# The second pass of a routed feed-forward block: accumulating output tiles chosen by a table, and one root and one reciprocal shared by two norms

## The diff under test

Which tiles are whole is no longer the even ones but those of a table of 13 tiles, so that 10 tiles accumulate (0, 1, 2, 5, 6, 9, 11, 12, 14, 15). The deviation (a root on ScalarE) and its reciprocal (on VectorE) of a tile's inner norm are computed together with those of the outer norm of the tile two before: 25 roots and 25 reciprocals of up to two columns in place of 46 and 46 of one. The moments, deviations and reciprocals are laid out so that the pairs lie side by side. The lags of the second pass are new on TensorE, ScalarE and VectorE.

```diff
--- before.py
+++ after.py
@@ -116,6 +116,8 @@
     STAGED_EARLY = 10
     FILL = 1 << 20
     TABLE = 32
+    BEHIND = 2
+    WHOLE = (3, 4, 7, 8, 10, 13, 16, 17, 18, 19, 20, 21, 22)
     assert C == P and T % CHUNK == 0 and H == HC * P
 
     xt_dram = x.rearrange("b t c -> (b t) c").rearrange("(n p) c -> p n c", p=P)
@@ -240,9 +242,9 @@
         xT = sb("xT", [P, 2, P])
         hT = sb("hT", [P, 3, H])
         st2 = sb("st2", [P, 2, SLOT_TILES, 6])
-        mv2 = sb("mv2", [P, 2, SLOT_TILES, 2])
-        sd = sb("sd", [P, 2, SLOT_TILES])
-        rs2 = sb("rs2", [P, 2, SLOT_TILES])
+        mv2 = sb("mv2", [P, SLOT_TILES + BEHIND, 2, 2])
+        sd = sb("sd", [P, SLOT_TILES + BEHIND, 2])
+        rs2 = sb("rs2", [P, SLOT_TILES + BEHIND, 2])
         shift = sb("shift", [P, SLOT_TILES])
         ln_eps = sb("ln_eps", [P, 1])
 
@@ -339,8 +341,8 @@
         s_res = sem("residual_sum")
         s_st2 = [sem("inner_stats"), sem("outer_stats")]
         s_mv2 = [sem("inner_moments"), sem("outer_moments")]
-        s_sd = [sem("inner_deviation"), sem("outer_deviation")]
-        s_rs2 = [sem("inner_rstd"), sem("outer_rstd")]
+        s_sd = sem("deviations")
+        s_rs2 = sem("rstds")
         s_tg = sem("times_gamma")
         s_zz = sem("inner_norm")
         s_shift = sem("outer_shift")
@@ -368,14 +370,15 @@
 
 
         def whole(s):
-            return s % 2 == 0
+            return s in WHOLE
 
         def whole_before(s):
-            return (s + 1) // 2
+            return len([w for w in WHOLE if w < s])
 
 
         def tile_pipeline(stages):
-            todo = [(s + lag, -lag, n, s, do) for n, (lag, do) in enumerate(stages) for s in range(SLOT_TILES)]
+            todo = [(s + lag, -lag, n, s, do) for n, (lag, do, *many) in enumerate(stages)
+                    for s in range(many[0] if many else SLOT_TILES)]
             for *_, s, do in sorted(todo, key=lambda t: t[:3]):
                 do(s)
 
@@ -383,6 +386,10 @@
             return nc.values_load_multi_w_load_instructions(
                 ap, engines=[engine], min_val=0, max_val=high,
                 skip_runtime_bounds_check_because="counts of tokens and of tiles, cut off on the chip")[1]
+
+        def norms_of(i):
+
+            return slice(0 if i < SLOT_TILES else 1, 2 if i >= BEHIND else 1)
 
         def tiles_of(q):
             return slice(q * TPC, (q + 1) * TPC)
@@ -710,9 +717,12 @@
                                        ACT.Relu, bias=w1s[:, n % SLOT_TILES, H + j:H + j + 1])
                 ins.then_inc(s_h, 1)
 
-            def deviation(n, s):
-                act.wait_ge(s_mv2[n], s + 1)
-                a.activation(sd[:, n, s:s + 1], mv2[:, n, s, 1:2], ACT.Sqrt, bias=ln_eps[:, 0:1]).then_inc(s_sd[n], 1)
+            def deviation(i):
+                if i < SLOT_TILES:
+                    act.wait_ge(s_mv2[0], i + 1)
+                if i >= BEHIND:
+                    act.wait_ge(s_mv2[1], i - BEHIND + 1)
+                a.activation(sd[:, i, norms_of(i)], mv2[:, i, norms_of(i), 1], ACT.Sqrt, bias=ln_eps[:, 0:1]).then_inc(s_sd, 1)
 
             def shifted_x1(s):
                 if whole(s):
@@ -724,7 +734,7 @@
                 if not whole(s):
                     act.wait_ge(s_shift, s + 1)
                     a.activation(rows3[:, s, 0:C], rows3[:, s, C:2 * C], ACT.Identity, bias=shift[:, s:s + 1],
-                                 scale=rs2[:, 1, s:s + 1]).then_inc(s_yy[0], 1)
+                                 scale=rs2[:, s + BEHIND, 1:2]).then_inc(s_yy[0], 1)
 
             act.wait_ge(s_cn, 1)
             act.wait_ge(s_fill, 2)
@@ -734,9 +744,9 @@
                 act.dma_start(sorted1[bass.ds(n_late[e - late.start] + e * BIN, P), :], filler[0]).then_inc(s_filled[0], 16)
             act.preload_act_table(ACT.Sqrt)
             tile_pipeline([(1.11, xT_copy), (2.55, relu)])
-            tile_pipeline([(2.35, lambda s: xT_copy(SLOT_TILES + s)), (3.49, lambda s: relu(SLOT_TILES + s)),
-                           (6.46, lambda s: deviation(0, s)), (8.27, lambda s: deviation(1, s)),
-                           (8.55, shifted_x1), (9.05, outer)])
+            tile_pipeline([(3.08, lambda s: xT_copy(SLOT_TILES + s)), (4.4, lambda s: relu(SLOT_TILES + s)),
+                           (7.01, deviation, SLOT_TILES + BEHIND),
+                           (9.88, shifted_x1), (9.64, outer)])
 
         @block.tensor
         def _(pe):
@@ -903,8 +913,8 @@
             second_expert = expert_of(1)
             tile_pipeline([(0.55, turn), (1.86, hidden), (3.47, lambda s: second(s, first_expert[s]))])
             keep_clock_up(28)
-            tile_pipeline([(-0.61, lambda s: turn(SLOT_TILES + s)), (1.39, lambda s: hidden(SLOT_TILES + s)),
-                           (2.68, lambda s: second(SLOT_TILES + s, second_expert[s]))])
+            tile_pipeline([(3.72, lambda s: turn(SLOT_TILES + s)), (5.12, lambda s: hidden(SLOT_TILES + s)),
+                           (6.64, lambda s: second(SLOT_TILES + s, second_expert[s]))])
 
         @block.vector
         def _(dve):
@@ -1194,41 +1204,41 @@
 
             def moments2(n, s):
                 dve.wait_ge(s_st2[n], s + 1)
-                v.bn_aggr(mv2[:, n, s, :], st2[:, n, s, :]).then_inc(s_mv2[n], 1)
+                v.bn_aggr(mv2[:, s + n * BEHIND, n, :], st2[:, n, s, :]).then_inc(s_mv2[n], 1)
 
             def times_gamma(s):
                 dve.wait_ge(s_mv2[0], s + 1)
                 dve.wait_ge(s_tps, SLOT_TILES + s + 1)
-                v.scalar_tensor_tensor(low(s), mid(s), mv2[:, 0, s, 0:1], gamma[:], ALU.subtract,
+                v.scalar_tensor_tensor(low(s), mid(s), mv2[:, s, 0, 0:1], gamma[:], ALU.subtract,
                                        ALU.mult).then_inc(s_tg, 1)
 
-            def rstd2(n, s):
-                dve.wait_ge(s_sd[n], s + 1)
-                v.reciprocal(rs2[:, n, s:s + 1], sd[:, n, s:s + 1]).then_inc(s_rs2[n], 1)
+            def rstd2(i):
+                dve.wait_ge(s_sd, i + 1)
+                v.reciprocal(rs2[:, i, norms_of(i)], sd[:, i, norms_of(i)]).then_inc(s_rs2, 1)
 
             def inner(s):
                 dve.wait_ge(s_tg, s + 1)
-                dve.wait_ge(s_rs2[0], s + 1)
-                v.scalar_tensor_tensor(mid(s), low(s), rs2[:, 0, s:s + 1], beta[:], ALU.mult,
+                dve.wait_ge(s_rs2, s + 1)
+                v.scalar_tensor_tensor(mid(s), low(s), rs2[:, s, 0:1], beta[:], ALU.mult,
                                        ALU.add).then_inc(s_zz, 1)
 
             def outer_shift(s):
 
-                dve.wait_ge(s_rs2[1], s + 1)
-                v.scalar_tensor_tensor(shift[:, s:s + 1], mv2[:, 1, s, 0:1], -1.0, rs2[:, 1, s:s + 1],
+                dve.wait_ge(s_rs2, s + BEHIND + 1)
+                v.scalar_tensor_tensor(shift[:, s:s + 1], mv2[:, s + BEHIND, 1, 0:1], -1.0, rs2[:, s + BEHIND, 1:2],
                                        ALU.mult, ALU.mult).then_inc(s_shift, 1)
 
             def outer_sum(s):
                 if whole(s):
                     dve.wait_ge(s_xsh, whole_before(s) + 1)
-                    v.scalar_tensor_tensor(low(s), mid(s), rs2[:, 1, s:s + 1], rows3[:, s, 2 * C:3 * C], ALU.mult,
+                    v.scalar_tensor_tensor(low(s), mid(s), rs2[:, s + BEHIND, 1:2], rows3[:, s, 2 * C:3 * C], ALU.mult,
                                            ALU.add).then_inc(s_yy[1], 1)
 
             dve.wait_ge(s_norm, 32)
-            tile_pipeline([(5.06, add_choice), (5.74, lambda s: stats2(0, s)), (6.01, lambda s: moments2(0, s)),
-                           (6.62, times_gamma), (6.74, lambda s: rstd2(0, s)), (6.86, inner),
-                           (7.28, lambda s: stats2(1, s)), (7.7, lambda s: moments2(1, s)),
-                           (8.21, lambda s: rstd2(1, s)), (8.48, outer_shift), (8.95, outer_sum)])
+            tile_pipeline([(4.81, add_choice), (4.99, lambda s: stats2(0, s)), (5.68, lambda s: moments2(0, s)),
+                           (5.91, times_gamma), (6.11, rstd2, SLOT_TILES + BEHIND), (6.46, inner),
+                           (7.15, lambda s: stats2(1, s)), (7.79, lambda s: moments2(1, s)),
+                           (8.43, outer_shift), (8.98, outer_sum)])
 
 
 # ---- launch: one core; inputs and outputs as the reference has them ----
```

## The computation

```python
def _layernorm(x, eps=1e-05):
    m = mean(x, axis=-1); v = var(x, axis=-1)
    return (x - m) / sqrt(v + eps)

def _L0_ffn_ref(x, gate_W, gate_b, W1, b1, W2, b2, ln_gamma, ln_beta):
    residual = x
    topk_vals, topk_idx = top_k(softmax(x @ gate_W + gate_b), 2)
    boost = x
    for i in range(2):
        eo = relu(boost @ W1[e] + b1[e]) @ W2[e] + b2[e]      # e = topk_idx[..., i]
        outs.append(eo)
        boost = boost + 0.5 * eo
    fused = sum(topk_vals[..., i] * outs[i] for i in range(2))
    return _layer_norm(residual + fused, ln_gamma, ln_beta)   # the inner norm

x = x + _layernorm(_L0_attn_ref(_layernorm(x), ...))
x = x + _layernorm(_L0_ffn_ref(_layernorm(x), ...))           # the outer norm
```

## Where the time went without the edit

| | |
|---|---|
| median of 3 runs | 170.95 us (170.81 to 173.79) |
| the profiled execution | 173.17 us, its span on the core 171.3 us |
| TensorE (PE) busy | 120.7 us, 70% |
| VectorE (DVE) busy | 129.8 us, 76% |
| ScalarE (ACT) busy | 96.3 us, 56% |
| GpSimd (POOL) busy | 101.0 us, 59% |

### Profiler output for the unedited kernel

The page is one execution under the profiler, slowest core; times in us unless marked ns, Lnnn a source line. Parts: engine busy times, 40 slices in busy tenths (PEclk is TensorE's granted clock), DMA queues, the critical chain, the costliest instruction groups (busy, mean ns, idle before and its releaser), DMA issues.

```text
span 171.3 us, 3295 instructions
## 1 busy us (share of the span) xinstructions
PE 120.7 (70%) x692; PEld 86.5 (50%) x692; DVE 129.8 (76%) x553; ACT 96.3 (56%) x342; POOL 101.0 (59%) x121
## 2 busy tenths in 40 slices
PE   0359959394652398349789999999699999999200
PEld 0224415152541376213568888864378777676100
DVE  0585999999987966784587665446459999999960
ACT  2296782466554239220456667630268998998740
POOL 7583142766468857772027777774000888878775
PEclk9999996879555555555999999999999999999955
DMA  4697000020201205261336769910899612221210
GB/s 129 168 334 201 0 2 2 0 61 0 63 0 37 77 16 174 68 179 49 85 72 187 232 212 341 322 50 0 245 363 333 176 34 31 29 48 24 31 21 12
DMA packets 20659, 18.86 MB, mean 110 GB/s; under 512 B 4135, under 2 KB 18945, under 8 KB 20640
## 3 DMA queue, kind: packets, MB, share of 16 engines
q1 hardware_dynamic: 15392, 12.86, 25.0%
q0 software_dynamic: 3952, 5.39, 11.2%
q10 hardware_dynamic: 1296, 0.41, 1.0%
HBM read 9.78 MB, written 10.72 MB: 120 GB/s over the span
## 4 chain that ended last, share of the span: by engine, by line
DVE 19%; PE 18%; issue 8%; SPq 7%; DMA 6%; POOL 4%; ACT 3%; DVEq 0%; POOLq 0%; ACTq 0%
SPq L439 6%; PE bank L885 6%; PE bank L872 5%; DMA rows<-sorted 4%; DVE rows L1202 3%; PE bank L864 3%; DMA sorted<-rows 3%; DVE rows L1188 2%; DVE mv L1197 2%; DVE rows L1224 2%; POOL sorted L547 2%; DVE rows L1212 2%; PE bank L887 2%; DVE shift L1218 2%; DVE st L1193 1%
## 5 line engine op out<-in xcount | busy, mean ns | idle before, releaser
L558 POOL DMA_INDIRECT sorted<-rows x23 | 22.6, 984 | 17.1 <-DVE rows L1150 15.6
L709 ACT ACTIVATE hT<-bank,w1s 128x128 f32<-128x128 f32 x92 | 28.5, 360 | 6.5 <-PE bank L872 6.4
L885 PE MATMUL bank<-w_all,hT 128*128 x184 | 29.9, 285 | 3.2 <-ACT hT L709 2.4
L872 PE MATMUL bank<-xT,w1s 128*128 128x128 f32 x184 | 30.4, 288 | 0.0
L885 PEld LDWEIGHTS bank<-w_all,hT 128*128 128x128 f32 x184 | 24.1, 191 | 6.4 <-issue 5.6
L872 PEld LDWEIGHTS bank<-xT,w1s 128*128 128x128 f32 x184 | 25.1, 196 | 1.5
L702 ACT ACTIVATE xT<-bank 128x128 f32<-128x128 f32 x46 | 12.6, 273 | 21.5 <-PE bank L864 21.5
L567 POOL DMA_INDIRECT o<-rows x12 | 12.3, 1023 | 18.2 <-DVE rows L1224 14.7
L571 POOL DMA_INDIRECT o<-rows x11 | 18.0, 1635 | 3.4 <-issue 3.1
L547 POOL DMA_INDIRECT sorted<-rows x16 | 16.4, 1026 | 4.6 <-issue 4.3
L864 PE MATMUL bank<-ident,rows 128*128 128x128 f32 x46 | 14.0, 305 | 2.6 <-DMA rows<-sorted 1.6
(11 more groups left out here) (147 smaller groups left out, 274.4 us busy)
## 6 DMA issues: line engine op xcount, KB each, us to landing
rows<-sorted SPq DMA_DIRECT2D x23, 196.0 KB, 3.8
sorted<-fill SPq DMA_DIRECT2D x9, 196.0 KB
rows<-sorted SPq DMA_DIRECT2D x23, 68.0 KB, 2.1
xin<-in_L_attn_x SPq DMA_DIRECT2D x4, 256.0 KB, 4.5
w_all<-in_L_ffn_W SPq DMA_DIRECT2D x1, 1024.0 KB, 7.2
o<-rows SPq DMA_DIRECT2D x4, 256.0 KB
sorted<-rows POOLq DMA_INDIRECT x39
o<-rows POOLq DMA_INDIRECT x23, 3.0
```

What stands on the lines that cost most here:

```text
L558: g.indirect_dma_start(sorted2, bass.IndirectOffsetOnAxis(ap=rows2[:, s, at:at + 1].bitcast(I32), axis=0), rows2[:, s, :], None, bounds_ch ...
L709: ins = a.activation(hT[:, n % 3, j * P:(j + 1) * P], psH[n % 2][:, j * P:(j + 1) * P], ACT.Relu, bias=w1s[:, n % SLOT_TILES, H + j:H + j ...
L872: ins = t.matmul(psH[n % 2][:, j * P:(j + 1) * P], w1s[:, n % SLOT_TILES, j * P:(j + 1) * P], xT[:, n % 2], start=True, stop=True)
L885: t.matmul(psE[n % 2][:, 0:C], hT[:, n % 3, j * P:(j + 1) * P], w2f[:, bass.ds(e * (HC * C) + j * C, C)], start=(j == 0), stop=False)
```

## Expected

It took GpSimd's queue of 23 writes and VectorE, nearly as full, to bound the second pass; both put the last write's end near 167.7 us, 1.0 to 1.9 us off, so 169.3 us from 170.95 us, range 167.9 to 170.9 us.

## On the chip

The edit saved 1.0% of the run time.

The changed kernel takes 0.9898 of the time before (95% interval 0.9856 to 0.9941): about 1.7 us less on 170.95 us. Its profiled execution took 169.59 us, its span 167.8 us. The two profiled executions also differ by 1.9 us before anything that was changed runs (the first pass's last scatter ends at 117.84 us before and at 115.98 us after), so not all of the 3.5 us between the spans is the change's doing. Times within the second pass are therefore counted from VectorE's third sum of expert output and row (128.36 us before, 126.34 us after), from which on the tiles come evenly. From the first pass's last scatter to this sum it was 10.52 us before and 10.36 us after, so this way of counting leaves out 0.16 us.

What follows compares the result with a forecast made beforehand.

Steps and rivals of the forecast that it cites:

- GpSimd's queue would set the end: Second pass: 23 indirect writes issued one after the other end at 167.7 us, or 168.6 us with the average write.
- never rests: GpSimd's queue before the change: 23 writes from 132.51 to 169.65 us, with only 0.3 us of issuing between them.
- the backlog that the prediction saw at the last tile: Before the change, VectorE ends its last tile at 166.63 us and GpSimd takes it up only at 168.62 us.
- part of which follows from VectorE's pace: Caveat on GpSimd's 37.14 us before the change: part of it follows VectorE's pace; no size given.
- The stretch was forecast at 35.5 us: GpSimd's second-pass writes: ten accumulating and 13 plain, with 0.3 us gaps, take 35.5 us in place of 37.14 us.
- the accumulating write: GpSimd's accumulating output write in the second pass: 1.55 us at the end of the run, used for all ten.
- The first write was forecast 0.3 us earlier: First tile of the second pass needs no VectorE sum after ScalarE, so GpSimd starts at 132.2 us.
- VectorE was forecast to end 0.8 us sooner: Second pass: 21 fewer reciprocals save 1.05 us, one more sum costs about 0.27 us; VectorE ends near 165.8 us.
- both limits agree: End of the second pass: GpSimd's queue and VectorE's last tile both give near 167.7 us, 1.0 to 1.9 us less.
- The feared wait at the joint reciprocal: Strongest way to slower: VectorE waits 0.15 us per tile, 3.4 us over 23 tiles, giving about 173 us.

## Review

### Why the prediction was right

The main cause: in the changed kernel GpSimd's queue of 23 indirect output writes sets the end, and the change both shortened that queue and let it run without waiting for VectorE: from its second write on each row has been done for 1.20 us or more when its write starts. Its stretch from the first write's start to the last one's end fell from 37.14 to 35.97 us, and its start came 0.29 us earlier, counted from VectorE's third sum of expert output and row. Together that is 1.46 us; the measured ratio, 0.9898 (0.9856 to 0.9941), is 1.7 us. Forecast were 169.3 us from 170.95 us, a ratio of 0.990.

- That GpSimd's queue would set the end after the change was right. With four more tiles accumulating, so that VectorE had about 1 us less work and GpSimd 1.85 us more, the kernel took 1.0058 of the time before against the changed one's 0.9898: 1.6% more, and 1.85 us or 1.1% by the traces. With the 21 reciprocals put back the time did not rise (0.9889).
- That GpSimd's queue "never rests" in the kernel before was a misreading of its 0.3 us gaps. An idle GpSimd starts a write 0.86 us after the row is done; before, it started those of tiles 0 to 18 after 0.79 to 0.90 us, so it was following VectorE, and the backlog that the prediction saw at the last tile (1.99 us) is that of the last four. After the change tile 16, for one, is written 2.69 us after its row is done, in place of 0.88 us. The prediction allowed for this without a size ("part of which follows from VectorE's pace"). With the even/odd table put back into the changed kernel the stretch was 36.62 us: by the traces 0.52 us of the 1.17 us come from the queue no longer following VectorE, and 0.65 us from the table.
- The stretch was forecast at 35.5 us and measured 35.97 us. The mis-sized term is the accumulating write: the forecast took 1.55 us, the figure of the end of the run, for all ten; they took 1.602 us on average (10 x 0.05 = 0.5 us).
- The first write was forecast 0.3 us earlier, because the first tile no longer needs a sum on VectorE, and came 0.29 us earlier. With the new table alone in the kernel before, under the old orders of work (the lags), it came the same 0.29 us earlier, so the reason was right. The new orders change the first write only where the first tile is whole: with the even/odd table put back into the changed kernel it was 0.35 us later than in the kernel before.
- VectorE was forecast to end 0.8 us sooner (1.05 us for the reciprocals, less 0.27 us for a sum) and, counted from the same third sum, ended 1.63 us sooner. Its step from tile to tile fell from 1.50 to 1.43 us, 0.07 us and not the 0.05 us of one reciprocal; the two aggregations now side by side start 0.16 us before the next instruction, where two apart had 0.09 us each. Where the rest of the difference comes from was not followed. The surplus does not show in the time: VectorE ends 3.19 us ahead of the last write.
- The prediction worked out the end from GpSimd's queue and from VectorE's last tile and found that both limits agree. That was half right: in the changed kernel VectorE is not the limit, but it is a close second. With the new table alone (0.9939 of the time before) the last plain writes waited for VectorE, with gaps of 0.67, 0.53 and 0.49 us in place of 0.30 us; with the shared root and reciprocal and the new orders alone (0.9973, interval up to 1.0013) the end moved by 0.17 us. Both together moved it by 1.46 us by the traces, more than the sum of the two parts, 0.91 us (0.74 and 0.17).
- The prediction's sum gave no term to the place of the accumulating tiles. That it came out near the measured time rests on their coming early: they put 1.9 us per tile on GpSimd, gaps counted, against 1.43 us on VectorE, so a stock of ready tiles builds up at once, and the plain writes of 1.32 us work it off at the end, when VectorE takes 1.70 us for a whole tile. With ten accumulating tiles placed mostly late the gaps before the early plain writes were up to 0.72 us in place of 0.30 us, and the last write ended 2.53 us later than in the changed kernel (1.0149 of the time before).
- The feared wait at the joint reciprocal did not come: the idle time before VectorE's 25 reciprocals is 0.0 us, where before the 46 had 0.6 us.

What stays open: how the gain splits between table and shared norm in device time, and how much of the shared norm's part belongs to the new orders, which no run tried apart. The intervals of the two halves (0.9886 to 0.9992 and 0.9932 to 1.0013) overlap, and the split above is that of one trace each.

### What to carry to other kernels

Where two engines in a row are both nearly full, the end is the later engine's first start plus the sum of its work, provided that it never waits: place the tiles that are slow for it and quick for the engine ahead at the start, and those of the other kind at the end. Read which engine that is from the time between the end of a tile's work on the engine ahead and its start on the later one, not from busy shares and not from the gaps alone: GpSimd was busy for 59% of the span before and after, with gaps of 0.30 us in both kernels, and yet followed VectorE before (tile 16 taken up after 0.88 us, as on an idle GpSimd) and set the end after (2.69 us). And saving on the engine ahead was worth little by itself here (0.17 us by the trace, with the new orders), but may be what keeps the later one from waiting.

### What the runs showed of the hardware

An accumulating indirect write of 128 rows took GpSimd 1.55 to 1.70 us and a plain one 0.98 to 1.11 us in the changed kernel, for rows of the same length. Longer rows did not make a write longer: the first pass's scatter, of rows three times as long (196 KB a tile against 64 KB), took GpSimd 0.985 us each, the plain output write 1.019 us. An idle GpSimd started a write 0.86 us after the row was done. A one-column reciprocal on VectorE is listed with 0.13 to 0.16 us, but the next instruction starts 0.04 to 0.07 us after its start, and one of two columns takes no longer (0.14 us).
